# Expert pages of 256 rows with a token-major second product, in an eight-core adaLN kernel

### What is the reference?

```python
    x = L0_attn_x
    mod = (_silu(L0_c) @ L0_wmod).reshape(L0_c.shape[0], 6, 1, -1)
    ...
    h = _layernorm(x, axis=-1) * (1 + ca) + sa
    x = x + ga * _L0_attn_ref(h)
    h = _layernorm(x, axis=-1) * (1 + cb) + sb
    x = x + gb * _L0_ffn_ref(h, ...)      # shared FFN + top-2 of 8 experts
    ...
    h = _layernorm(x, axis=-1) * (1 + ca) + sa
    x = x + ga * _L1_attn_ref(h, L1_attn_W_qkv, L1_attn_W_out)
    h = _layernorm(x, axis=-1) * (1 + cb) + sb
    x = x + gb * _L1_ffn_ref(h, ...)

        def _ffn(x, w1, b1, w2, b2):            # D_MODEL 128, D_FF 512
            h = jax.nn.gelu(x @ w1.T + b1)
            return h @ w2.T + b2
        logits = xf @ router_w.T + router_b
        routing = jax.nn.softmax(logits, axis=-1)
        sel_w, sel_idx = jax.lax.top_k(routing, TOP_K)
```

### Which lines change?

Pages have 256 rows (at most 39 of them). The second product takes the activations as stationary operand and the weights as moving operand, so its result has tokens on the partitions; the ACT pass and the transpose back go, and DVE adds a bias row, which comes with the weights (1160 in place of 1032 floats a row). Six weight slots in place of four, three split slots in place of two. Two chunks of 256 columns share a PSUM bank. A batch can open two pages of an expert. The counts are bf16 and need five matmuls a batch. The first batch's shift and scale rows are spread over the partitions by a matmul with ones. Both lists of stages are new; the second covers four pages of 256 a turn in place of two of 512.

```diff
-B = 512
+B = 256
+PER = 4
 SUB = B // P
 NTILE = (TOPK * NB * S + NR * (B - 1)) // B
-WROW = 2 * FF + NC + 1 + 3
+SROW = 2 * FF + NC + 1 + 3
+WROW = SROW + D
...
-XR, WG, WR = 3, 4, 2
+XR, WG, WR = 4, 6, 3
+WG_EARLY, WR_EARLY = 4, 2
...
+def page_row(w, t):
+
+    return w["wg"][t % WG][:, SROW:SROW + D].unsqueeze(1).broadcast_to([P, SUB, D])
...
             sp.dma_start(cT[:, :, :], ins["cT"]).then_inc(s["c_in"], 16)
+            load_x(0)
             sp.dma_start(wmod[:, 0, :, :], ins["wmod"][:, 0, :, :]).then_inc(s["c_in"], 16)
-            load_x(0)
...
-            load_rows(0, 1, SA, SB, s["bc0"])
             load_rows(1, NB, SA, SB, s["bc1"])
...
+            first_rstd(0)
+            first_rstd(1)
+            stages["first_rstd"] = lambda b: first_rstd(b) if b >= 2 else None
...
+            pe.wait_ge(s["shifts"], 1)
+            pe.matmul(TB[:, 0:2 * D], ones[0:1, :], modrow[0:1, SA:CA + 1, :].rearrange("p k d -> p (k d)"), start=True,
+                      stop=True).then_inc(s["row0_ps"], 1)
...
-                pe.matmul(RANKS[:, 0:NT, :], before, selp[:, :, :], start=True, stop=False)
-                for t in range(NT - 1):
-                    pe.matmul(RANKS[:, t + 1:NT, :], ones,
-                              selp[:, t, :].unsqueeze(1).broadcast_to([P, NT - 1 - t, NR]), start=False, stop=(t == NT - 2))
+                pe.matmul(RANKS, counting[:, 1, :], selp[:, :, :], start=True, stop=False)
                 for t in range(NT):
-                    i = pe.matmul(RANKS[:, NT, :], ones, selp[:, t, :], start=(t == 0), stop=(t == NT - 1))
+                    i = pe.matmul(RANKS[:, t + 1:NT + 1, :], counting[:, 0, :],
+                                  selp[:, t, :].unsqueeze(1).broadcast_to([P, NT - t, NR]), start=False, stop=(t == NT - 1))
...
-    RING = 4
+    RING = 2 * NC
...
         def g_bank(i):
-            return PS[:, 1 + i % 2, :]
+            return PS[:, 1 + i // 2 % 2, B * (i % 2):B * (i % 2 + 1)]
...
-                if t == WG:
+                if t < WG:
                     pool.wait_ge(earlier["owners"], 2)
-                pool.wait_ge(s["yT"], t - WG + 1)
+                    pool.wait_ge(earlier["x2"], NB)
+                else:
+                    pool.wait_ge(s["ytok"], t - WG + 1)
                 load_weights(pool, ins, w, t)
...
-            def result(t):
-                act.wait_ge(s["mm2"], NC * (t + 1))
-                if t >= 2:
-                    act.wait_ge(s["y_ps"], t - 1)
-                act.activation(yT[:, t % 2, :], Y, ACT.Identity, bias=page_bias(w, t, NC)).then_inc(s["yT"], 1)
...
-            def transpose_y(t):
-                banks[0].take(s["ytok"], t + 1)
-                pe.wait_ge(s["yT"], t + 1)
-                for f in range(SUB):
-                    i = pe.transpose(XO[:, f * P:(f + 1) * P], yT[:, t % 2, f * P:(f + 1) * P], ident)
-                i.then_inc(s["y_ps"], 1)
...
             def second_product(i):
-                t, c = divmod(i, NC)
-                pe.wait_ge(s["g"], i + 1)
-                if i == 0:
+
+                t, f = divmod(i, SUB)
+                pe.wait_ge(s["g"], NC * (t + 1))
+                if t == 0:
                     pe.wait_ge(earlier["o_used"], NB)
-                elif c == 0:
-                    pe.wait_ge(s["yT"], t)
-                pe.matmul(Y, second_weights(w, t, c), g[:, i % RING, :], start=(c == 0),
-                          stop=(c == NC - 1)).then_inc(s["mm2"], 1)
+                else:
+                    pe.wait_ge(s["ytok"], t)
+                for c in range(NC):
+                    n = pe.matmul(Y[:, f, :], g[:, (NC * t + c) % RING, f * P:(f + 1) * P], second_weights(w, t, c),
+                                  start=(c == 0), stop=(c == NC - 1))
+                n.then_inc(s["mm2"], 1)
...
             def token_major(t):
-                dve.wait_ge(s["y_ps"], t + 1)
+                dve.wait_ge(s["mm2"], SUB * (t + 1))
                 if t >= 2:
                     dve.wait_ge(s[f"store{t % 2}"], 16 * (t // 2))
-                dve.tensor_copy(ytok[:, t % 2, :], XO).then_inc(s["ytok"], 1)
+                dve.tensor_tensor(ytok[:, t % 2, :].rearrange("p (f d) -> p f d", f=SUB), Y, page_row(w, t),
+                                  ALU.add).then_inc(s["ytok"], 1)
```

More of the change, by code:

```diff
@@ L71 @@
 TABLE_COLS = 0
-for _name, _n in (("ident", P), ("ones", P), ("before", P), ("rank", NR), ("weight_row", NR), ("upto", NR * NR),
+for _name, _n in (("ident", P), ("ones", P), ("before", P), ("rank", NR), ("upto", NR * NR),
                   ("page", NTILE), ("row", 1), ("head", NH), ("lane", QB), ("turn", HG), ("turn_scaled", HG),
@@ L203, in inverse_root, with rows_of, blocks_of @@
     pool.tensor_tensor(dst, dst, half, ALU.pow).then_inc(ready, 1)
-XR, WG, WR = 3, 4, 2
+XR, WG, WR = 4, 6, 3
+WG_EARLY, WR_EARLY = 4, 2
+def rows_of(t):
+    return [t[:, k, :] for k in range(t.shape[1])]
+def blocks_of(t):
+    return [t[:, k, :, :] for k in range(t.shape[1])]
 def load_page(sp, dram, w, t):
@@ L245, in first_layer @@
     mod_d, pair_d = dram["mod"], dram["pair"]
-    ident, ones, before = tab("ident"), tab("ones"), tab("before")
+    ident, ones = tab("ident"), tab("ones")
     with ExitStack() as ctx:
@@ L286, in first_layer @@
         dm, th = sb("dm", [P, NT]), sb("th", [P, NT])
-        selp, rk, pm = sb("selp", [P, NT, NR]), sb("rk", [P, NT, NR]), sb("pm", [P, TOPK, NT, NR])
+        selp, rk, pm = sb("selp", [P, NT + 1, NR], BF16), sb("rk", [P, NT, NR]), sb("pm", [P, TOPK, NT, NR])
         SEL, row_f = sb("SEL", [P, 2, TOPK, NT, NR]), sb("row_f", [P, TOPK, NT])
+        counting = sb("counting", [P, 2, P], BF16)
         fill, page, free = sb("fill", [P, NR]), sb("page", [P, NR]), sb("free", [P, 1])
-        total, opens, opened = sb("total", [P, NR]), sb("opens", [P, NR]), sb("opened", [P, NR, NR])
+        total, some, opens, opened = sb("total", [P, NR]), sb("some", [P, NR]), sb("opens", [P, NR]), sb("opened", [P, NR, NR])
         upto, new_page = sb("upto", [P, NR]), sb("new_page", [P, NR])
-        older, taken, owns = sb("older", [P, NR]), sb("taken", [P, NR]), sb("owns", [P, NTILE, NR])
+        older, back, begun, ended = sb("older", [P, NR]), sb("back", [P, NR]), sb("begun", [P, NTILE, NR]), sb("ended", [P, NTILE])
         in_old, owner, owner_new = sb("in_old", [P, NT, NR]), sb("owner", [P, NTILE]), sb("owner_new", [P, NTILE])
+        owned = sb("owned", [P, NTILE])
         g = sb("g", [P, 2 * NC, S])
@@ L310, in first_layer @@
         weights = [(wsh[:, :], ins["wsh"]), (rw[:, :], ins["rw"]), (rb[:, :], ins["rb"].broadcast_to([P, NR]))]
-        zero_parts = [(t, min(t + 6, NTILE)) for t in range(0, NTILE, 6)]
+        zero_parts = [(t, min(t + 12, NTILE)) for t in range(0, NTILE, 12)]
         def sync(sp):
@@ L709, in modulate_first @@
                     dve.wait_ge(s["o_used"], b - 2)
-                ch.did(dve.tensor_tensor(h, n_tok[:, :, :], rows(CA, b), ALU.mult))
+                scale, shift = (rows(CA, b), rows(SA, b)) if b else (first_row(CA), first_row(SA))
+                ch.did(dve.tensor_tensor(h, n_tok[:, :, :], scale, ALU.mult))
                 ch.wait()
-                dve.tensor_tensor(h, h, rows(SA, b), ALU.add).then_inc(s["htok"], 1)
+                dve.tensor_tensor(h, h, shift, ALU.add).then_inc(s["htok"], 1)
             def bounds(b):
@@ L830, in place @@
                 pl.wait()
-                if n in (0, 1, 3, 4, 6):
+                if n in (0, 1, 2, 4, 5, 7):
                     st.wait()
@@ L837, in place @@
                 elif n == 1:
-                    pl.did(dve.tensor_scalar(opens[:, :], total[:, :], 0.0, None, ALU.is_gt))
+                    pl.did(dve.tensor_scalar(some[:, :], total[:, :], 0.0, None, ALU.is_gt))
                 elif n == 2:
+                    pl.did(dve.scalar_tensor_tensor(out=opens[:, :], in0=total[:, :], scalar=float(B), in1=some[:, :],
+                                                    op0=ALU.is_gt, op1=ALU.add))
+                elif n == 3:
                     pl.did(dve.tensor_tensor(opened[:, :, :], opens[:, :].unsqueeze(1).broadcast_to([P, NR, NR]),
                                              tab("upto").rearrange("p (a b) -> p a b", a=NR), ALU.mult))
-                elif n == 3:
+                elif n == 4:
                     pl.did(dve.tensor_reduce(upto[:, :], opened[:, :, :], AX_X, ALU.add))
-                elif n == 4:
+                elif n == 5:
                     pl.did(dve.tensor_tensor(new_page[:, :], upto[:, :], opens[:, :], ALU.subtract))
-                elif n == 5:
+                elif n == 6:
                     pl.did(dve.tensor_scalar(new_page[:, :], new_page[:, :], float(B), free[:, 0:1], ALU.mult, ALU.add))
-                elif n == 6:
+                elif n == 7:
                     pl.did(dve.scalar_tensor_tensor(out=older[:, :], in0=page[:, :], scalar=float(B), in1=new_page[:, :],
```

(102 more changed lines are left out.)

136 lines of the change are left out of this document (75 added, 61 removed), and 91 rows, old and new, of tables (FIRST_ORDER, SECOND_ORDER).

### Where does the old version spend its time?

The page is one execution under the profiler, slowest core; times in us unless marked ns, Lnnn a source line. Parts: engine busy times, 40 slices in busy tenths (PEclk is TensorE's granted clock), DMA queues, the critical chain, the costliest instruction groups (busy, mean ns, idle before and its releaser), DMA issues. The chain is left out here.

```text
span 549.0 us, 8291 instructions; the slowest of 8 cores (529.9 to 549.0 us)
## 1 busy us (share of the span) xinstructions
PE 469.5 (86%) x2488; PEld 302.6 (55%) x2488; DVE 310.7 (57%) x1061; ACT 290.1 (53%) x639; POOL 250.3 (46%) x277
## 2 busy tenths in 40 slices
PE   3299889999977795899999999999999897779765
PEld 1154555666645442666666665666656564547554
DVE  2979997888774411222322357576756555665532
ACT  1267555866533221455555558585766847346521
POOL 0435557886785570133225876455537262331000
PEclk9589997999997796999999999999999998787867
DMA  7589400000010124047445553233331101100000
GB/s 203 150 242 286 111 7 33 30 34 27 34 40 34 38 77 173 19 155 224 153 147 163 150 161 115 80 92 96 86 104 29 59 21 39 35 26 1 1 2 20
DMA packets 27213, 47.99 MB, mean 87 GB/s; under 512 B 4496, under 2 KB 12696, under 8 KB 27168
## 3 DMA queue, kind: packets, MB, share of 16 engines
q1 hardware_dynamic: 19760, 26.90, 17.3%
q0 software_dynamic: 7408, 20.55, 12.4%
HBM read 30.89 MB, written 16.54 MB: 86 GB/s over the span
## 5 line engine op out<-in xcount | busy, mean ns | idle before, releaser
L1255 PE MATMUL PS<-g,wg 128*128 128x512 f32 x184 | 89.2, 599 | 0.0
L407 POOL DMA_INDIRECT pair_d<-a_h_tok,ROWI x64 | 63.8, 997 | 33.4 <-DVE ROWI L867 19.1
L1131 ACT ACTIVATE g<-PS,wg 128x512 f32<-128x512 f32 x92 | 62.1, 689 | 31.7 <-PE PS L1246 31.5
L1097 POOL DMA_INDIRECT yg<-y_d,ROWI x64 | 65.7, 1027 | 17.7 <-issue 16.2
L227 POOL TENSOR_TENSOR wl<-wg,wh 128x512 fp32r<-128x512 f32 x21 | 26.8, 1274 | 50.2 <-DVE wh L222 49.6
L1453 DVE TENSOR_REDUCE nm<-PS 128x1 f32<-128x512 f32 (+1 forms) x64 | 31.9, 550 | 28.2 <-PE PS L1302 26.6
L1244 PE MATMUL PS<-xh,wh 128*128 128x512 f32 x92 | 45.9, 499 | 2.2 <-DVE xl L1400 1.4
L201 POOL TENSOR_TENSOR rstd<-mv,eps 128x4 f32<-128x4 f32 (+1 forms) x16 | 3.6, 224 | 91.0 <-DVE mv L190 90.5
L1167 ACT ACTIVATE E<-PS,nm 128x512 f32<-128x512 f32 (+1 forms) x64 | 36.4, 580 | 16.3 <-DVE nm L1453 15.5
L1255 PEld LDWEIGHTS PS<-g,wg 128*128 128x128 f32 x184 | 32.0, 189 | 21.5 <-issue 16.5
L616 PE MATMUL PS<-a_g,a_wsh 128*128 128x512 f32 x64 | 38.2, 716 | 6.4 <-DVE X L926 5.9
(11 more groups left out here) (228 smaller groups left out, 1044.2 us busy)
## 6 DMA issues: line engine op xcount, KB each, us to landing
xg<-pair_d SPq DMA_DIRECT2D x23, 256.0 KB
y_d<-ytok SPq DMA_DIRECT2D x23, 256.0 KB
pair_d<-a_zeros SPq DMA_DIRECT2D x3, 1536.0 KB, 15.7
X<-in_x SPq DMA_DIRECT2D x8, 256.0 KB, 7.5
a_BC<-mod_d SPq DMA_DIRECT2D x8, 192.0 KB, 7.6
pair_d<-a_zeros SPq DMA_DIRECT2D x1, 1280.0 KB, 24.5
a_BC<-mod_d SPq DMA_DIRECT2D x8, 128.0 KB, 3.6
LATE<-mod_d SPq DMA_DIRECT2D x8, 128.0 KB, 11.6
```

Source lines behind the costliest of these rows:

```text
L407: pool.indirect_dma_start(pair_d, bass.IndirectOffsetOnAxis(ap=ROWI[:, b, k, t:t + 1], axis=0), h2_tok[:, b % 3, t, :], None).then_inc(s[f ...
L1097: pool.indirect_dma_start(yg[:, b % 2, k, t, :], None, dram["y"][0:done * B], bass.IndirectOffsetOnAxis(ap=ROWI[:, b, k, t:t + 1], axis=0) ...
L1131: act.activation(g[:, i % RING, :], g_bank(i), ACT.Gelu_apprx_tanh, bias=page_bias(w, t, c)).then_inc(s["g"], 1)
L1255: pe.matmul(Y, second_weights(w, t, c), g[:, i % RING, :], start=(c == 0), stop=(c == NC - 1)).then_inc(s["mm2"], 1)
```

### What were the times without the change?

| | |
|---|---|
| time, median of 3 runs | 551.2 us (548.68 to 551.53) |
| the profiled execution | 550.77 us, span of its slowest core 549.0 us |
| spans of the eight cores | 529.9 to 549.0 us |
| busy PE / PEld / DVE / ACT / POOL | 469.5 / 302.6 / 310.7 / 290.1 / 250.3 us |
| expert first product (L1244 + L1245 + L1246) | 45.9 + 35.9 + 36.3 us busy on PE |
| expert second product (L1255) | 89.2 us busy on PE |
| page transposes (L1226 in, L1233 out) | 13.8 + 13.8 us busy on PE |
| ranks (L591, L593 in three shapes, L596) | 3.0 + 3.3 + 3.2 + 3.0 + 8.7 us busy on PE |
| weights of a page (L216, POOL) | 23 DMAs, 23.1 us busy |

### What was predicted before the run?

The prediction took PE to bound both halves, with DVE close behind in the first part. Its terms, 32 + 9 + 7 + 4 = 52 us, brought 551 to about 499 us, 80% range 478 to 528 us.

### Faster or slower?

The edit cost 4.7% of the run time.

The kernel after takes 575.69 us (median of 573.14 to 582.14), the kernel before 549.94 us (548.06 to 551.53) beside it: a ratio of 1.0473, 95% interval 1.0418 to 1.0528. It became slower. PE is TensorE's matmuls, DVE VectorE, ACT ScalarE, POOL GpSimd.

The account below looks back on a forecast made before the run.

Parts of the forecast that it names:

- what PE is spared there counts almost fully among the pages: Page stretch, PE busy 95.3 of 100 us: work taken off PE there should shorten the kernel by nearly as much.
- The pages' work: Both products and the transposes back on PE, with 15% fewer page rows: 235 us become about 203, 32 us less.
- The other way the prediction named: Pages: PE waits for split, gelu and freed result bank, 1.5 us a page, 59 us, ending near 558; slower 0.07.
- The counts of tokens (ranks): Before the pages: PE's 21 us become an estimated 4; with DVE nearly as full, 9 of the 17 us count.
- the earlier start: Kernel start: without the trip through device memory batch 0 begins near 14 us, not 22.8; 7 us remain as gain.
- The end behind the last page: Thin end of the kernel: layer 1's batches can begin after fewer pages, so less is left there, 4 us gained.

### Why was the prediction wrong?

The prediction was 499 us, 52 less than before; the measurement is 575.7, 26 more. The step that failed is the sentence that "what PE is spared there counts almost fully among the pages": PE was spared work there, and waiting took its place. Of the 77 us between forecast and result some 57 lie on both dies, as the undisturbed one lost 5 us (533.2 to 538.4 us, medians) where 52 were to be gained; some 20 more lie on two cores of the slower die. (One die of the chip is slower than the other with both kernels; undisturbed cores are those of the faster one. A turn is one pass of the second part's lists, 1024 rows: two pages before, four after. PE is TensorE.)

- Main cause of the outcome. On the slowest core PE's busy time fell from 469.5 to 433.7 us, and the time in which PE stands rose from 79.5 to 139.7 us, 48 us of it between the first and the last page. On an undisturbed core the work fell by 33.6 us and the standing grew by 39.6, 31 of it between the first and the last page. A turn of pages alone, which took 14.2 us with PE busy throughout, takes 18.0 us; in it PE stands 1.9 us for gelu and 1.2 us for the low part of the weights, which POOL makes. Leaving 1.8 to 1.9 us of matmuls out of such a turn shortened it by 1.8 us in the kernel before and by 1.1 us in the kernel after, so PE's work alone no longer sets the pace there. Beside a batch of layer 1 it was worth only 0.9 us in the kernel before already.

- The pages' work. The prediction added up busy times, each group's busy time over its count being taken as what one matmul costs PE. But the records of matmuls overlap. The 512-column matmuls of the first product follow each other every 0.23 us (not 390 ns), those of the second every 0.43, and the 256- and 128-column ones of the new pages every 0.118 and 0.112. By such distances a page held PE 7.05 us before and holds it 3.43 us now, 162 us for 23 pages and 134 for 39: 28 us less, where 32 were forecast. In the prediction's own measure the agreement is gone: the busy times of the pages' groups rose from 235 to 252 us in place of falling to 203, the first product's to 146 us in place of 100, while the second product's 90.7 us are the 90 forecast. So that 28 lies near 32 is in part luck. The Trainium skill, "Perfetto Trace Analysis", section "Identifying the Most-Contended Engine", says that the busy share of matmuls is not a good measure of how close a kernel is to its limit, as pipelined instructions look smaller in a trace. The trace agrees on the measure and not on the direction: here the records look larger, 485 ns of busy time for each instruction of the second product of before against 0.43 us between two.

- The other way the prediction named, at 7%, is what happened in kind: shorter pages leave PE waiting, some 1.5 us a page, for 558 us in all. Measured among pages alone are 4.5 us a page against 3.43 of work, so 1.1 us of waiting or of longer distances; over 39 pages that would be 42 us, an estimate. What was overlooked is that half the rows also give half the PE work behind which to hide a page's fixed steps: a gelu of 256 columns takes ACT 0.47 us, one of 512 took 0.69. And the new second product cannot begin before the page's last gelu, which PE shows as waits of 0.93 us; chunk by chunk it had waited 1.7 us in the whole page part. The token-major form alone, with 512 rows in the old lists, took 624.4 us, with 38.6 us of waits for gelu on an undisturbed core; how much of that is due to where its stages were put, that run doesn't tell.

- Taking the waits away gave little. On undisturbed cores (538.5 us) a second product one page later gave 535.5 us, a lighter split of the weights 531.7, ACT without table switches 538.7, and later product, lighter split and another order on DVE together 535.2; none of these runs brought the kernel's own time below that of the kernel before. With the three edits, later turns of pages alone took 15.3 us on one undisturbed core, so there the waits for gelu and split had been most of the loss (17.2 to 19.4 on the others); but in the first pages PE now stood 16 to 20 us for the rows of a page to be loaded, in place of 8 to 12. Beside the batches, the waits for gelu fell from 13.2 to 4.1 us and those for the exponentials of the attention rose from 5.5 to 12.9. So the next waits behind these two are the loads of the rows and the attention's exponentials. Which change would free all of them stays open.

- The counts of tokens (ranks) and the earlier start were to give 16 us; 1 to 2 came. The ranks' matmuls did shrink, from 21 to 7 us of busy time where 4 were forecast, batch 0 began 8.7 us sooner (14.1 in place of 22.8 us), PE did 11.4 to 15.5 us less in the first part, and the pages still began only 2 us sooner on both cores. DVE was busy 84.4 of 90 us in the middle of that part, 80.4 before. The prediction had seen that second full engine, and still counted 9 and 7 us. That DVE is what held this part is argued from these rows; no run tested it.

- The end behind the last page was to get 4 us shorter. It got 17 us shorter on an undisturbed core (94 to 77 us), as layer 1 began 24 to 26 us sooner. But its work went in among the pages, whose part grew from 236 to 260 us there, and the last three batches still come after the last page, which comes 23 us later: 44.4 us lie between the fifth and the sixth batch in place of 17.3. So what the end gained the page part lost, and more.

- The slowest cores. Two cores of the slower die lost about 20 us more than the undisturbed ones: their turn with a batch takes 37.5 us, where the others take 32.2 to 33.2. On one of them DVE began the maxima of the scores 3.0 to 3.7 us after the record of the last matmul before them had ended, where undisturbed cores took 0.02 to 0.03 us. With the page's result taken ahead of these maxima on DVE, where PE had stood 4.9 us in each turn, the turn stayed at 37.4 to 38.1 us on the slowest core and PE stood at other places. Why the signals come late, and why they cost only this kernel's page part (before, that core took 234 us for its pages, no more than the undisturbed one with 236), stays open; so the cause of these 20 us is not shown.

### What carries over to other kernels?

Before counting spared work of a full engine as time, ask what else happens in the shorter step: when this tile was halved, PE's work for it halved (7.05 to 3.43 us), but the chain from product to activation to product did not. Take the work of a pipelined engine from the distance between its instructions, not from the sum of their records, and compare it with the pace at which the lists repeat; the difference is the waiting. When one wait is taken away, look at once for the next: here the loads of the rows and the attention took over, and the gain on undisturbed cores was 3 to 7 us. Shortening the chain, or keeping the large tile with the other parts of the change, was not tried.

### What did the hardware show unexpectedly?

- PE's granted clock, at 1.00 (2.4 GHz) from 218 to 457 us before, fell to 0.5 (1.2 GHz) for 6.8 us in four turns on end on core 1 of after, each time about 1 us before the end of a wait of 4 to 5 us. So part of each such wait was paid again: when its work came back, PE ran at half its rate for some 5.7 us, which is an estimated 2.9 us lost. In windows of core 1 (before the wait, the wait, behind it):

```profile
343.00:353.00 10.00, 7.99 (x72) 6.35 (x72) 4.80 (x7) 8.56 (x17) 8.20 (x9) 1.00 0.31 92
353.00:358.00 5.00, 0.36 (x2) 0.39 (x3) 1.60 (x5) 3.96 (x10) 1.77 (x3) 0.85 0.16 39
358.00:365.00 7.00, 6.98 (x42) 6.81 (x45) 6.73 (x13) 2.63 (x9) 3.15 (x3) 0.62 0.53 150
```

- Short matmuls were hardly dearer by the column. In fp32 the second product's 512-column matmuls follow each other every 0.43 us and the 128-column ones every 0.112 us, 0.84 and 0.88 ns a column; in fp32r the first product's take 0.23 us with 512 columns and 0.118 with 256, 0.45 and 0.46 ns. (The trace has two records for each fp32 matmul of the program; the distances are between records.) What made the smaller pages slow was not the size of PE's instructions.

- On one die the end of a matmul reached DVE late. Of the maxima that wait for the mask matmuls, those on cores 4 to 7 began 0.02 to 0.03 us after the matmul's record had ended; on core 1 those of the second half of the scores began 3.0 to 3.7 us after it, in four turns on end.
